# Softmax message passes of a graph network: messages and adds one turn later on VectorE, sums one step later on TensorE

**Profile.** The page is one execution under the profiler, slowest core; times in us unless marked ns, Lnnn a source line. Parts: engine busy times, 40 slices in busy tenths (PEclk is TensorE's granted clock), DMA queues, the critical chain, the costliest instruction groups (busy, mean ns, idle before and its releaser), DMA issues. The chain is left out here.

```text
span 8077.0 us, 125410 instructions
## 1 busy us (share of the span) xinstructions
PE 4739.4 (59%) x34986; PEld 3945.7 (49%) x34987; DVE 3851.1 (48%) x11738; ACT 1874.2 (23%) x4889; POOL 5556.2 (69%) x5840
## 2 busy tenths in 40 slices
PE   2555553333356555557777767777666666566665
PEld 2445453333344444445555545555455555466665
DVE  5344432222232111147777757777566666444444
ACT  1333331111112222222222232222222222111111
POOL 3777766777737777737777557777377777277776
PEclk8767765556558777767878878888855555666666
DMA  4666642222223333335555455555344444244443
GB/s 125 200 193 195 190 143 80 77 77 78 78 60 93 92 92 91 83 97 167 167 167 167 121 152 166 169 167 167 92 114 115 117 114 114 71 131 131 130 133 100
DMA packets 730163, 1012.26 MB, mean 125 GB/s; under 512 B 358264, under 2 KB 399288, under 8 KB 729752
## 3 DMA queue, kind: packets, MB, share of 16 engines
q1 hardware_dynamic: 516328, 550.62, 22.8%
q0 software_dynamic: 213552, 458.86, 21.4%
HBM read 912.10 MB, written 96.87 MB: 125 GB/s over the span
## 5 line engine op out<-in xcount | busy, mean ns | idle before, releaser
L750 POOL DMA_INDIRECT gat_rows<-xw_table,gat_index x2496 | 2364.9, 947 | 1087.4 <-issue 721.3
L1982 PE MATMUL bank<-gat_msg_s,gat_hot 128*128 128x264 f32 (+1 forms) x4992 | 1594.1, 481 | 187.3 <-DVE acc L1904 135.5
L1982 PEld LDWEIGHTS bank<-gat_msg_s,gat_hot 128*128 128x128 f32 x4992 | 1152.2, 272 | 455.2 <-DVE acc L1904 210.2
L750 POOL DMA_INDIRECT att_rows<-pre_table,att_index x832 | 786.8, 946 | 378.3 <-issue 246.4
L799 PE MATMUL bank<-gcn_msg_s,gcn_hot 128*128 128x128 f32 x3328 | 641.3, 372 | 690.1 <-DVE acc L809 666.4
L750 POOL DMA_INDIRECT msg_rows<-pre_table,msg_index x832 | 788.2, 947 | 350.9 <-issue 252.4
L750 POOL DMA_INDIRECT gcn_rows<-x_table,gcn_index x832 | 801.2, 963 | 313.2 <-issue 253.3
L750 POOL DMA_INDIRECT gcn_rows<-in_x,gcn_index x832 | 807.1, 970 | 299.4 <-issue 248.2
L799 PEld LDWEIGHTS bank<-gcn_msg_s,gcn_hot 128*128 128x128 f32 x3328 | 610.5, 283 | 718.1 <-DVE acc L809 576.8
L1883 DVE TENSOR_TENSOR gat_msg_s<-gat_rows,bank 128x2112 f32<-128x2112 f32 (+1 forms) x312 | 622.8, 1996 | 6.8 <-ACT bank L1792 0.6
L990 PE MATMUL bank<-gcn_rel,gcn_rhot 100*128 100x128 f32 x1664 | 311.8, 364 | 534.5 <-DVE gcn_rhot L936 534.5
(11 more groups left out here) (304 smaller groups left out, 8563.0 us busy)
## 6 DMA issues: line engine op xcount, KB each, us to landing
gat_hot_half<-edge_hots SPq DMA_DIRECT2D x312, 256.0 KB
gat_dhot<-dst_hots SPq DMA_DIRECT2D x312, 256.0 KB
gcn_dst<-dst_rows SPq DMA_DIRECT2D x104, 512.0 KB, 7.7
gcn_ids<-rel_rows SPq DMA_DIRECT2D x104, 400.0 KB
gat_rows<-xw_table,gat_index POOLq DMA_INDIRECT x2496
edge_hots<-gcn_hot_half SPq DMA_DIRECT2D x104, 256.0 KB, 5.6
dst_hots<-gcn_dhot SPq DMA_DIRECT2D x104, 256.0 KB, 3.4
next_rows<-gcn_coming SPq DMA_DIRECT2D x104, 256.0 KB
```

The source lines that it names most:

```text
L750: pool.indirect_dma_start(self.rows[n.q][:, j, :], None, self.table, bass.IndirectOffsetOnAxis(ap=self.index[n.q][:, j:j + 1], axis=0))\
L1982: ins = pe.matmul(bank_of(n, g)[:, 0:wide], hot[n.q][:, j, :], msg[q][:, j, :], start=j == n.groups[g].start, stop=j == n.groups[g].stop - 1)
```

**Starting point.**

| | before |
|---|---|
| measured, median of 3 | 8053.72 us |
| the profiled execution's own time | 8078.73 us |
| its span in the trace | 8077.0 us |
| GpSimd (POOL) busy | 5556.2 us (69%) |
| TensorE matmul (PE) busy | 4739.4 us (59%) |
| VectorE (DVE) busy | 3851.1 us (48%) |
| the message products, x312, first to last start | 3576.0 to 6896.7 us |
| one `scale` of the accumulator, 128x264 | 0.42 us |
| one message product of the third pass, 128x1088 | 1.28 us |

**Computes.**

```python
for gw, a_s, a_d, gb, aw, ab, g, b in layers:
    res = x @ aw + ab
    x = _gat(x, src, dst, gw, a_s, a_d, gb, n) + res
    x = jax.nn.silu(_bn_train(x, g, b))

def _gat(x, src, dst, W, a_src, a_dst, bias, n_nodes):
    ...
    logits = leaky_relu(al_s[src] + al_d[dst], 0.2)
    m = segment_max(logits, dst)
    e = exp(logits - m[dst])
    denom = segment_sum(e, dst)
    out = segment_sum((e / denom[dst])[:, :, None] * xw[src], dst)
```

**Change tried.** VectorE's turn gets another order: messages move from step t-2 to step t-3 and from behind the logits to a place between the ends and the logits; the adds move from step t-3 to t-4 and t-5. TensorE's sums go from step t-3 to t-4. ScalarE's `widen` goes from step t-1 to t-2 and to the end of its turn. The kept fades get four places in place of two, and the block numbers that `maxima` loads are kept for the adds.

```diff
@@ scalar
-                pipeline(act, (0, gather.bring_index(act)), (2, pack), (2, bring), (1, hots.widen(act, summed, BLOCKS_OF)), (3, fading), (3, power))
+                pipeline(act, (0, gather.bring_index(act)), (2, pack), (2, bring), (3, fading), (3, power), (2, hots.widen(act, summed, BLOCKS_OF)))
@@ vector, maxima
-                    first = n.turn is None and n.total(1, 0) == 0
-                    ids = blocks_of(nc, dve, m, n, not first)
-                    earlier[:], ids = ids[:-n.blocks], ids[-n.blocks:]
+                    back = 3 if n.turn is not None else min(3, n.total(1, 0))
+                    ids = blocks_of(nc, dve, m, n, back)
+                    known.clear()
+                    at = 0
+                    for k in range(back, 0, -1):
+                        size = BLOCKS_OF[(n.r - k) % TURN_STEPS]
+                        known[k] = ids[at:at + size]
+                        at += size
+                    ids = ids[at:]
@@ vector, adds
                 def adds_early(n):
-                    ids = earlier or blocks_of(nc, dve, m, n)
-                    scale(n, 0, ids)
-                    if n.blocks > 1:
-                        add(n, 0, ids)
-
-                def adds_late(n):
-                    ids = earlier or blocks_of(nc, dve, m, n)
+                    ids = known.pop(2, None)
                     if n.blocks == 1:
-                        add(n, 0, ids)
-                    for g in range(1, n.blocks):
+                        return
+                    ids = ids or blocks_of(nc, dve, m, n)
+                    for g in range(TWO):
                         scale(n, g, ids)
                         add(n, g, ids)
-                    earlier.clear()
+
+                def adds_late(n):
+                    ids = known.pop(3, None) or blocks_of(nc, dve, m, n)
+                    for g in range(n.blocks) if n.blocks == 1 else range(TWO, n.blocks):
+                        scale(n, g, ids)
+                        add(n, g, ids)
@@ vector
-                pipeline(dve, (1, scan), (2, maxima), (1, run_ends), (1, cut_ends), (2, logits), (2, keep_fade), (3, adds_early),
-                         (2, messages), (3, adds_late))
+                pipeline(dve, (1, scan), (2, maxima), (5, adds_late), (1, run_ends), (1, cut_ends), (3, messages), (4, adds_early),
+                         (2, logits), (2, keep_fade))
@@ tensor
-                pipeline(pe, (1, turn), (3, sums(0)), (1, turn_back), (2, dst_gather), (1, pick), (3, sums(1)))
+                pipeline(pe, (1, turn), (4, sums(0)), (1, turn_back), (2, dst_gather), (1, pick), (4, sums(1)))
```

More of the change, by code:

```diff
@@ L713, in wait_past, with blocks_of @@
         eng.wait_ge(sem, value)
-def blocks_of(nc, eng, m, n, with_last=False):
-    more = BLOCKS_OF[n.r - 1] if with_last else 0
+def blocks_of(nc, eng, m, n, back=0):
+    more = sum(BLOCKS_OF[(n.r - k) % TURN_STEPS] for k in range(1, back + 1))
     groups = ds(n.before(BLOCKS_OF, -more), more + n.blocks)
@@ L1730, in gat_pass @@
         turn_ps, back_ps, pick_ps, row_ps, sum_ps, e_ps, own_ps = m.ps[0], m.ps[1], m.ps[2], m.ps[3], m.ps[4:6], m.ps[6], m.ps[7]
-        kept = [own_ps[:, q * MOST * HEADS:(q + 1) * MOST * HEADS].rearrange("p (g h) -> p g h", g=MOST) for q in range(TWO)]
+        kept = [own_ps[:, q * MOST * HEADS:(q + 1) * MOST * HEADS].rearrange("p (g h) -> p g h", g=MOST) for q in range(RING)]
         powers = e_ps[:, 0:ROWS].rearrange("p (b h) -> p b h", b=BATCH)
@@ L1794, in _ @@
                 hots.start(act)
-                pipeline(act, (0, gather.bring_index(act)), (2, pack), (2, bring), (1, hots.widen(act, summed, BLOCKS_OF)), (3, fading), (3, power))
+                pipeline(act, (0, gather.bring_index(act)), (2, pack), (2, bring), (3, fading), (3, power), (2, hots.widen(act, summed, BLOCKS_OF)))
             @block.vector
             def _(dve):
-                earlier = []
+                known = {}
                 def scan(n):
@@ L1890, in keep_fade @@
                     dve.wait_ge(faded, n.total(1, 1))
-                    dve.tensor_copy(kept[q][:, 0:n.blocks, :], fade[q][:, 0:n.blocks, :]).then_inc(fade_kept, 1)
+                    dve.tensor_copy(kept[n.q][:, 0:n.blocks, :], fade[q][:, 0:n.blocks, :]).then_inc(fade_kept, 1)
                 def scale(n, g, ids):
@@ L1896, in scale @@
                     wait_past(dve, added, n.before(BLOCKS_OF, g))
-                    dve.tensor_tensor(by_head, by_head, kept[n.of(TWO)][:, g, :].unsqueeze(2).to_broadcast([P, HEADS, c + 1]), ALU.mult)\
+                    dve.tensor_tensor(by_head, by_head, kept[n.q][:, g, :].unsqueeze(2).to_broadcast([P, HEADS, c + 1]), ALU.mult)\
                         .then_inc(scaled, 1)
```

**Outcome.** The kernel now needs 9.1% more time.

The changed kernel took 8780.81 us (median of 8 runs, 8773.86 to 8790.4) against 8052.67 us before: a ratio of 1.0905, 95% interval 1.0893 to 1.0916. It is 9.05% or about 729 us slower. The profiled execution took 8771.35 us, its span is 8769.6 us (before 8077.0 us).

What follows compares the result with a forecast made beforehand. The prediction took GpSimd's gathers, 10.0 us a step, as the bound; stalls for row buffers freed later add 83 + 13 = 96 us, and shorter drains give some 10 us back: 8140 us, range 8030 to 8230 us.

Steps and rivals of the forecast that it cites:

- GpSimd sets the pace, and no order on VectorE can shorten it: In the changed passes GpSimd's gathers run unbroken but for issue, eight per step in 10.0 us, whatever VectorE's order.
- The row buffers come free a turn later, with 0.7 us left: Gather of step n+4 waits for step n's later messages; one-block turns keep 0.7 us; stalls total 96 us.
- 2.15 us from the end of the gather to landing, and 0.93 us from there to the scan: First terms of the 9.6 us path from step n+2's last gather to the product that frees the row buffers.
- The scan, maxima and ends at 3.36 us: VectorE's stretch in the same 9.6 us path, between the scan's start and the scale, add and product.
- The late adds that hold TensorE and the ends: Three turns after four-block maxima, two late adds delay TensorE's sums and the ends by an amount like those maxima's 2.4 us.
- Less backlog at the drains gives 10 us back: At the three pass ends less work is left to drain, which returns some 10 us.

**Why the prediction was right in direction and wrong in cause and size.**

**The main cause.** The change put the logits at the end of VectorE's turn. The next turn's scan hangs on them through ScalarE, which does exponential, widening and copy in that order, and through TensorE's transpose; the product and the adds, which had covered this stretch, now stand ahead of the logits. With two more costs on the same serial turn (more block numbers to load, and `turn_back`, TensorE's transpose of the scanned maxima back, held behind sums that wait for late adds) it became longer than the 10.0 us that GpSimd's gathers of a step take. In the first pass a turn took 12.9 us on average (900 us of the trace hold 70 scans, before 90). The idle time of VectorE shows the parts: +410 us ahead of the scan, +250 us at the loads of block numbers, +213 us ahead of the ends, less 155 us of older waits, for a measured loss of 729 us. Runs that took one part out agree: moving the 1.04 us widening out of the stretch gave back 124 us, the copy ahead of the exponential 188 us, fewer block numbers 132 us, turn_back ahead of the sums 159 us; the last three together 307 us. So more than half of the loss, about 422 us, stays with the later messages, adds and sums themselves. Eight row buffers on top of the three gave a further 176 us of it. The remaining 246 us were not taken apart: in that kernel GpSimd waits 247.5 us inside the passes (37.0 us before) for indices that ScalarE brings behind the logits, and the scan for a transpose that stands behind sums. Nor does a run separate TensorE's clock, which was 0.72 in the first pass (0.80 before): after 5.16 us of idleness eight of its matmuls took 3.89 us at the lower level, the next eight 2.03 us at the higher, and VectorE waited for them.

**GpSimd sets the pace, and no order on VectorE can shorten it.** Its second half held: no kernel here was faster than the one before. The first half held only for the kernel before, where gathers followed each other with 0.30 us of issue between. The forecast kept it for the changed kernel, and there VectorE's turn set the pace: GpSimd stood idle 1800.4 us ahead of the gathers (1087.4 us before).

**The row buffers come free a turn later, with 0.7 us left.** Right as a mechanism, wrong in rank and size. It was priced at 96 us. With four buffers in place and three other parts out (ScalarE's copy ahead of its exponential, fewer block numbers, `turn_back` ahead of the sums), two gathers in the trace started 0.77 to 0.78 us after a product ended, and eight buffers gave 176 us back. In the changed kernel itself the same eight buffers gave only 26 us: inside the passes GpSimd then waited 641 us for indices that ScalarE brings in the slow turn. So the direction was right in part by luck: the one cost that the forecast priced is not the one that set the time.

**2.15 us from the end of the gather to landing, and 0.93 us from there to the scan.** This is the step that failed. The path from the gather to the scan was taken from the start of a pass, where ScalarE has nothing else to do. In the steady changed kernel a step's last gather ended at 4235.59 us, and the copy of a landed step came at 4239.99 us, behind an exponential at 4238.77 us and a widening, and the scan at 4241.66 us. Over the passes the copy waited for rows 88.6 us in all, before 368.4 us: the scan had come to hang on the logits and not on the rows. The forecast followed the data of one step and left out what the step two earlier holds: ScalarE's order, and the copy's buffer of two.

**The scan, maxima and ends at 3.36 us** were timed with the old code. The new maxima load 7 block numbers a turn on average in place of 3.5; the idle time for it rose from 0.40 to 1.20 us a turn. This term was missing from the sum, though the diff shows it. With 3.5 numbers a turn again the kernel took 8643.46 us, 132 us less.

**The late adds that hold TensorE and the ends** were seen and given a like amount to 2.4 us; VectorE stood idle there for 213 us more in 78 four-block steps, 2.7 us each. The mechanism and the size of one were right, but the sum let the row buffers' slack swallow most of it; `turn_back` ahead of the sums gave 159 us back.

**Less backlog at the drains gives 10 us back.** It went the other way: GpSimd's three gaps behind the passes took 348.8 us, before 331.7 us, 17 us more. VectorE's chain became longer, not shorter.

The range ended at 8230 us because the sum had one limit, the row buffers, and let GpSimd absorb the rest. The Trainium skill, in Perfetto Trace Analysis, Optimization Strategy, says that the same gap repeated on the engine that should be saturated can mean too few buffers. This case's runs agree only in part: the gaps were there, and eight buffers alone gave 26 us of 729, with three other parts out 176 us.

The Trainium skill, in Perfetto Trace Analysis, Per-instruction lifecycle, says that a GpSimd DMA's profiled end is that of its descriptors and not of its data. The trace agrees: with those three parts out, a gather ended at 4238.14 us and the copy that waited for it began at 4240.10 us, 1.96 us later.

**What to carry to other kernels.**

When an operation moves within an in-order engine's turn, ask not only what it waited for, but what its old place covered: find the value that crosses from the end of one turn to the start of the next, follow it through the other engines' orders and the small rings, and add up the stretch. A transfer that waits for nothing in the trace says how fast the kernel can be, not how much the compute turn may grow: here 10.0 us of gathers stood over a VectorE turn with 7.7 us of work, and in the other 2.3 us VectorE already stood idle, mostly for block numbers, for its own results and for TensorE; ScalarE's copy waited for rows only 0.4 us a turn. Parts that lie in one loop don't add up: three that gave 479 us one by one gave 307 us together. And a wait can cost more than its own length: an engine whose matmuls come back at the lower clock level behind it holds the next engine longer.

**What the runs showed of the hardware.**

Loading block numbers for dynamic addresses costs VectorE time although no instruction shows it: 3.5 more numbers a turn added 250 us of idle time in 312 turns, 0.23 us a number by this difference, listed as "issue" ahead of the next instruction; with 5.25 fewer there it fell by 319 us, 0.19 us a number. A gather that waits for a product's semaphore starts 0.77 to 0.78 us after the product's end, where one that follows another gather starts after 0.30 us. Eight matmuls of the sums (128x264) took 3.89 us behind 5.16 us of idleness, at a granted clock of 0.51, and 2.03 us at 1.00.
